# The five engines' loops over batches and feed-forward tiles, written out

## The chip, the cores and the metric

The kernel runs on one core of a Trainium2 chip. Its five engines each run an instruction stream of their own and meet only at semaphores: TensorE (PE in the profile, with its weight loads as PEld), VectorE (DVE), ScalarE (ACT), GpSimd (POOL) and SyncE (SP), which here only issues DMAs. The metric is the time of one execution on the device in microseconds (us); less is better.

## The reference, cut to what matters

One block of a transformer with modulation by `c`, for x of 8 batches, 512 tokens and 256 columns:

```python
mod = (_silu(c) @ wmod).reshape(8, 6, 1, -1)      # sa, ca, ga, sb, cb, gb
h = _layernorm(x) * (1 + ca) + sa
xn = layernorm(h) * gamma + beta                  # inside the attention
tok_k, tok_q, tok_v = split(xn @ w_tok.T, 3)      # 16 heads of 16 columns
attn = (tok_q @ tok_k.T + pos_q @ pos_k.T) / scale + bias_table[rel]
x = x + ga * (softmax(attn) @ tok_v)
h = _layernorm(x) * (1 + cb) + sb
gate, y = fp4_linear(h, w_gate), fp4_linear(h, w_up)     # 704 columns
x = x + gb * fp4_linear(_silu(gate) * y, w_down)
```

`fp4_linear` first rounds both its operands, in blocks of 16, to a scale times one of eight magnitudes.

## The kernel before

The program is written engine by engine; each engine has one function, and the order of its instructions is written by hand. There is no scheduler. All five functions have the same three parts.

**Preparation** (about the first 75 us): weights are loaded, transposed and rounded, tables of the position bias are made, and the first batch is normalised and projected.

**Attention**, about 75 to 640 us. A batch has 16 units (`UNITS`): four groups of four heads, times four tiles of 128 keys. `attend(b, u)` on each engine is its share of unit u of batch b:
- PE writes scores S to a bank for the row maxima (`scores`, L1732), four tiles to a unit and eight units (`LEAD`) ahead, and transposed scores (`score_T`, L1769), and multiplies exponentials by values (`weigh`, L1786).
- DVE takes the row maximum of each score tile (`maxima`, L1358; one is a custom instruction with a read of its accumulator) and adds the bias to two of the four heads (`add_bias`, L1384).
- ACT copies the other two heads' scores (`copy_middle`, L1075), and POOL adds their bias (L687); ACT takes the exponentials (L1067, L1089).
- One PSUM bank, `psM`, serves all small jobs in turn. `MISC_AT` gives each unit one: the next batch's tokens transposed (xT0 in unit 2, xT1 in unit 3), its queries and keys projected (p0 in unit 4, then p1 to p3), maxima transposed (m0 to m3), outputs (o0 to o3) and values (v0, v1).

So while batch b is attended, batch b+1 is projected, and batch b+2 is normalised (`prep`: DVE L1226, ACT L1081, POOL L641 to L655). Projected queries and keys go out to DRAM and come back in another layout. For group 0 the path is: ACT copies p0 twice (`evac_qk`, L982 and L984), POOL subtracts (`qk_low`, L661), SP stores (`qk_out`, L469), then SP first serves the row maxima of group 2 (`m_in`, L507, which waits for POOL's `m_low`, L672), and only then loads (`qk_in`, L455, four DMAs). PE's first score tile of the next batch waits for these four (`qk_loaded`, L1732, first tile of a group).

The loop over batches is a hardware loop (`Fori`) on every engine, from the unit at which that engine's window starts to the same unit one batch later: DVE's window goes from unit 3 to unit 18, which is unit 2 of the next batch. The loops run over batches 1 to 5 on SP, 0 to 5 on POOL, ACT and DVE, and 0 to 6 on PE. What comes before and after them, on DVE the window of batch 6 and then the last batch, is already written out one instruction after another.

**Feed-forward part**, about 680 us to the end: 32 tiles of 128 tokens, in `dve_step`, `pool_step` and so on, which work on several tiles at different depths. `steps` runs them for the four tiles of each batch: the first and last batch written out, and batches 1 to 6 in a `Fori` on every engine.

Inside a `Fori` the batch is a register. Each semaphore wait then compares with a register that is computed from it just before, as in

```python
def qk_out(b, g):
    wait(sp, qk_loaded[g], 64 * b)
    settled(sp)
    sp.wait_ge(split_lo, split(b, g) + 1)
```

and each DMA's address in DRAM is computed likewise. In the profile these are FUSED_REGOPS, ALU_OP and MOVE, on the engine's own sequencer. `settled` puts a bare instruction between two waits.

Of the kernel before, what the change touches and what calls it, by code (L numbers as in the profile page):

```python
# [40 lines left out]
B, S, D, H, DH = 8, 512, 256, 16, 16  # L41
# [28 lines left out]
def adaln_block(nc, x, gamma, beta, w_pos, w_tok, bias_t, bias_r, w_gate, w_up, w_down, c, wmod, pe_t, out):  # L70
    ctx = ExitStack()
    with ctx:  # L72
# [270 lines left out]
        def steps(eng, step):  # L343

            for j in range(QT):
                step(0, j, lambda d: j + d >= 0)
            with eng.Fori(1, B - 1) as i:
                for j in range(QT):
                    step(i, j, lambda d: True)
            for j in range(QT):  # L350
                step(B - 1, j, lambda d: j + d < QT)
# [51 lines left out]
        def _(sp):  # L403
# [143 lines left out]
            def sp_window(b, first, prep, last):  # L547
                if prep:
                    x_next(b + 2)
                    mod_rows_next(b + 2)  # L550
                if not first:
                    x1_out(b - 1)
                    sp.wait_ge(x1_stored, 16 * b)
                    settled(sp)
                sp.dma_start(XRES, x[b].rearrange("(t p) d -> p t d", p=P)).then_inc(xres_loaded, 16)
                if not first:
                    sp.wait_ge(fin_mul, NG * b)
                    settled(sp)
                sp.dma_start(GA, mod_d[b, 2 * D:3 * D].partition_broadcast(P)).then_inc(ga_loaded, 16)
                if not last:  # L560
                    qk_out(b + 1, 0)
                m_in(b, 2)
                if not last:
                    qk_in(b + 1, 0)
                    qk_out(b + 1, 1)
                    qk_in(b + 1, 1)
                m_in(b, 3)
                if not last:
                    qk_out(b + 1, 2)
                    qk_in(b + 1, 2)  # L570
                    qk_out(b + 1, 3)
                    m_in(b + 1, 0)
                    qk_in(b + 1, 3)
                    m_in(b + 1, 1)
# [1 line left out]
            sp.wait_ge(mods_stored, 32)  # L576
            sp.wait_ge(su_ready, 20)
            sp_window(0, True, True, False)
            with sp.Fori(1, B - 2) as b:
                sp_window(b, False, True, False)  # L580
            sp_window(B - 2, False, False, False)
            preparation_done(sp)
# [22 lines left out]
            def sp_step(i, j, inside):  # L605
# [7 lines left out]
                if inside(-QT):  # L613
                    store(i - 1, j)
                    res_in(i, j)
                    if j == QT - 2:
                        sp.wait_ge(f["yg"], t - 2)
                        settled(sp)
                        gate_in(i)

            steps(sp, sp_step)
            for j in range(QT):
                store(B - 1, j)
# [5 lines left out]
        def _(pool):  # L629
# [49 lines left out]
            def add_bias(b, u, heads=(1, 2)):  # L679

                g, kt = divmod(u, QT)
                n = b * UNITS + u
                y0 = P * kt
                for j in heads:
                    pool.wait_ge(st_copied, 2 * n + j)
                    p = middle(kt)[:, j - 1, :]
                    nc.gpsimd.tensor_tensor(p, p, H32[:, HG * g + j, y0:y0 + S][:, ::-1], ALU.add)\  # L687
                        .then_inc(biased_pool, 1)
# [96 lines left out]
            def window(b, prep):  # L785
                for u in range(4, 4 + UNITS):
                    attend(b, u, prep, False)
# [2 lines left out]
                pool.wait_ge(h_loaded[g], 16)  # L790
            for u in range(4):
                add_bias(0, u)
            with pool.Fori(0, B - 2) as b:
                window(b, True)
            window(B - 2, False)
            def f_rstd(t):
# [73 lines left out]
            def pool_step(i, j, inside):  # L870
# [14 lines left out]
                if inside(2):  # L885
                    f_xlow(t + 2, j % 2)

            steps(pool, pool_step)
            f_add(B - 1, 0)
            f_hround(TILES - 1, (TILES - 1) % 2)  # L890
# [5 lines left out]
        def _(act):  # L896
# [226 lines left out]
            def window(b, prep):  # L1123
                for u in range(2, UNITS + 2):
                    attend(b, u, False, prep)
# [3 lines left out]
                copy_middle(0, 0, j)  # L1129
            for u in range(2):  # L1130
                attend(0, u, False)
            with act.Fori(0, B - 2) as b:
                window(b, True)
            window(B - 2, False)
            def f_evac_xT(t, s):
# [50 lines left out]

            f_silu(0)
            steps(act, act_step)
            for t in (TILES - 2, TILES - 1):
                f_evac_hT(t, t % 2)  # L1190
# [3 lines left out]
        def _(dve):  # L1194
# [224 lines left out]
            def attend(b, u, prep, last):  # L1419
                nb, v, _ = unit(b, u)  # L1420
                kb, kg, tiles = group_tiles(b, u + LEAD)
                if last and u + LEAD >= UNITS:
                    tiles = []
                add_bias(nb, v, 0)
                maxima(kb, kg, tiles[0:2])
                for what, k, g, idx in uses(b, u - 1, last) if u > 2 else ():
                    if what == "o":
                        divide(k, g, idx)
                if not bias_on_pe(v, 1):
                    add_bias(nb, v, 1)  # L1430
                if late(nb, v):
                    add_bias_late(nb, v)
                if prep and u in (5, 16):
                    aggregate(2 * (b + 2) + (u == 16))
                if prep and u == 6:
                    shift_of(b, 0, (ln_xn, QT * (b + 2)))
                if prep and u == 17:
                    shift_of(b, 1, (ln_xhat, QT * (b + 3)))
                maxima(kb, kg, tiles[2:3])
                if prep:  # L1440
                    if u in (3, 4):
                        norm1_stats(b + 2, ALL[2 * (u - 3):][:2])
                    if u in (12, 15):
                        norm2_stats(b + 2, ALL[2 * (u == 15):][:2])
                maxima(kb, kg, tiles[3:4])

            def window(b, prep):
                for u in range(3, UNITS + 3):
                    attend(b, u, prep, False)

            for u in range(3):
                attend(0, u, False, False)
            with dve.Fori(0, B - 2) as b:
                window(b, True)
            window(B - 2, False)
            def f_stats(i, j):
# [150 lines left out]
        def _(pe):  # L1607
            pe.wait_ge(ident_made, 2)

            def su(n):  # L1610

                if n >= 7:
                    pe.wait_ge(su_evac, n - 6)
                return PS[:, n % 7, :]

            pe.wait_ge(s_wtok, 16)
            for kc in range(KC):
                for n, tiles in enumerate((range(4), range(4, 6))):
                    b = su(2 * kc + n)
# [4 lines left out]
            b = su(4)  # L1624
# [5 lines left out]
            for n in range(3):  # L1630
                b = su(5 + n)
# [5 lines left out]
            for kc in range(KC):  # L1637
                b = su(8 + kc)
# [4 lines left out]
            for g in range(NG):  # L1643
                b = su(10 + g)
# [194 lines left out]
            score_T(0, 0, 2)  # L1839
            for u in range(2):  # L1840
                attend(0, u, False)
            with pe.Fori(0, B - 1) as b:
                for u in range(2, UNITS + 2):
                    attend(b, u, False)

# [109 lines left out]
```

## Time and profile before

| | us |
|---|---|
| median of 3 runs | 969.52 (968.38, 969.52, 976.58) |
| the profiled execution, its own time | 974.38 |
| its span, first to last instruction | 972.6 |
| DVE busy in the span | 864.1 (89%) |
| PE busy | 798.7 (82%) |
| POOL busy | 767.7 (79%) |
| ACT busy | 646.5 (66%) |

The profiled execution lies 4.86 us above the median and 2.2 us under the slowest of the three runs; 1.8 us of its time lie outside the span. The share of busy time is an average over the three parts, which have different limits.

### The profile page before, as it was taken

The page shows a single profiled execution, that of the slowest core. Times are in us where ns is not written, and L with a number is a line of the kernel's source. Part 1 is how long each engine was busy: PE and PEld are TensorE (multiplying, and loading weights), DVE is VectorE, ACT ScalarE, POOL GpSimd, SP SyncE. Part 2 cuts the span into 40 slices and gives each one's busy share as a digit, 9 for nine tenths or more (in the row PEclk, how much of TensorE's full clock was granted, in tenths as well). Part 3 has the DMA queues.
Part 4 walks back from the last instruction along what each step waited for, and adds up shares of the span by engine and source line. Part 5 has one row for each costly group of instructions (what it writes and reads, how often), then busy time and mean ns, then how long its engine had stood idle before and what let it go on. Part 6 is the DMA issues. An engine that isn't in the chain of part 4 may idle for free. (4 is left out here: it accounts for less than half of the span.)

```text
span 972.6 us, 18186 instructions
## 1 busy us (share of the span) xinstructions
PE 798.7 (82%) x4020; PEld 348.4 (36%) x4020; DVE 864.1 (89%) x2114; ACT 646.5 (66%) x1219; POOL 767.7 (79%) x816
## 2 busy tenths in 40 slices
PE   3447889889879889879879889876798888888887
PEld 1223223323323323323323323222354555454554
DVE  3899979989888889889889989986999999999994
ACT  3442889989988989999989988855333333433332
POOL 2476679978878878979879977733789999999994
PEclk9876999999999999999999999989799999999999
DMA  8894212222222222222221222200211121211211
GB/s 299 282 257 156 62 45 67 78 71 66 77 71 66 77 71 66 77 72 64 79 79 56 67 70 65 82 12 6 71 39 44 65 59 38 65 59 38 65 34 49
DMA packets 58235, 76.90 MB, mean 79 GB/s; under 512 B 8168, under 2 KB 48752, under 8 KB 58176
## 3 DMA queue, kind: packets, MB, share of 16 engines
q1 hardware_dynamic: 53120, 63.74, 21.6%
q10 hardware_dynamic: 5056, 12.59, 3.5%
q14 instruction: 49, 0.40, 0.1%
q8 instruction: 10, 0.16, 0.1%
HBM read 58.08 MB, written 17.97 MB: 78 GB/s over the span
## 5 line engine op out<-in xcount | busy, mean ns | idle before, releaser
L1358 DVE CUSTOM_DVE_ANT_0 PS<-PS,arena 128x512 f32<-128x512 f32 x512 | 342.4, 708 | 2.7 <-PE PS L1732 2.2
L1732 PE MATMUL PS<-KS,QS 112*128 112x512 f16 x512 | 198.8, 396 | 47.6 <-DMA KS<-qk_d 26.8
L1067 ACT ACTIVATE PT<-PT 128x512 f32<-128x512 f32 (+1 forms) x288 | 206.4, 719 | 12.8 <-DVE PT L1384 11.5
L1384 DVE TENSOR_TENSOR PT<-PS,arena 128x512 f32<-128x512 f32 x224 | 153.4, 687 | 50.8 <-PE PS L1769 38.1
L1769 PE MATMUL PS<-QS,KS 114*128 114x512 f16 x512 | 166.5, 387 | 23.8 <-ACT PM L1075 10.6
L687 POOL TENSOR_TENSOR PT<-PT,arena 128x512 f32<-128x512 f32 x120 | 151.8, 1274 | 24.8 <-ACT PT L1075 24.6
L1786 PE MATMUL PS<-PT,Vc 128*32 128x512 f32 x768 | 139.0, 615 | 23.3 <-ACT OT L1064 13.4
L687 POOL TENSOR_TENSOR PM<-PM,arena 128x512 f32<-128x512 f32 x120 | 150.7, 1274 | 8.8 <-ACT PM L1075 8.8
L1863 PE MATMUL PS<-WGU,XnT 128*128 128x512 f16 (+1 forms) x576 | 123.9, 371 | 27.1 <-DVE arena L1565 25.0
L1732 PEld LDWEIGHTS PS<-KS,QS 112*128 112x128 f16 x512 | 49.7, 97 | 203.8 <-issue 94.6
L1901 PE MATMUL PS<-WDN,arena 128*128 128x256 f32 (+1 forms) x384 | 99.3, 388 | 3.3 <-ACT arena L1166 3.3
L1075 ACT ACTIVATE PT<-PS 128x512 f32<-128x512 f32 x120 | 71.4, 595 | 37.6 <-PE PS L1769 36.7
L1769 PEld LDWEIGHTS PS<-QS,KS 114*128 114x128 f16 x512 | 50.1, 98 | 109.7 <-issue 28.4
L1863 PEld LDWEIGHTS PS<-WGU,XnT 128*128 128x128 f16 x576 | 55.1, 99 | 93.5 <-POOL XnT L819 24.9
L1171 ACT ACTIVATE arena<-PS 128x704 f32<-128x704 f32 x32 | 24.2, 757 | 83.7 <-PE PS L1863 83.7
L1075 ACT ACTIVATE PM<-PS 128x512 f32<-128x512 f32 x120 | 70.8, 590 | 10.6 <-PE PS L1769 10.5
L1901 PEld LDWEIGHTS PS<-WDN,arena 128*128 128x128 f32 (+1 forms) x384 | 67.0, 189 | 21.7 <-issue 10.6
L1358 DVE DVE_READ_ACCUMULATOR2_ANT mx<- 128x1 f32 x512 | 71.9, 140 | 0.0
L1067 ACT ACTIVATE PM<-PM 128x1024 f32<-128x1024 f32 x64 | 67.2, 1050 | 2.5 <-DVE PM L1394 2.5
L1786 PE MATMUL PS<-PM,Vc 128*32 128x512 f32 x256 | 68.2, 612 | 0.0
L1185 ACT ACTIVATE arena<-arena 128x704 f32<-128x704 f32 x32 | 25.3, 790 | 59.7 <-POOL arena L855 59.7
L661 POOL TENSOR_TENSOR QHL<-QF,QHL 128x512 f16<-128x512 f32 x32 | 38.8, 1212 | 25.4 <-ACT QF L984 25.4
(167 smaller groups left out, 1513.6 us busy)
## 6 DMA issues: line engine op xcount, KB each, us to landing
qk_d<-QHL SPq DMA_DIRECT2D x32, 256.0 KB, 2.1
QS<-qk_d SPq DMA_DIRECT2D x64, 128.0 KB, 2.8
KS<-qk_d SPq DMA_DIRECT2D x64, 128.0 KB, 2.8
arena<-rows_h ACTq DMA_DIRECT2D x4, 1792.0 KB, 12.6
X<-x SPq DMA_DIRECT2D x8, 512.0 KB, 3.6
MODL<-mod_d SPq DMA_DIRECT2D x16, 256.0 KB, 3.6
wraw<-x SPq DMA_DIRECT2D x8, 512.0 KB, 3.6
x_d<-wraw SPq DMA_DIRECT2D x8, 512.0 KB, 2.9
```

The lines of the kernel that those rows point to most:

```text
L661: nc.gpsimd.tensor_tensor(QHL[:, g % 2, 1], QF[:, :], QHL[:, g % 2, 0], ALU.subtract).then_inc(split_lo, 1)
L687: nc.gpsimd.tensor_tensor(p, p, H32[:, HG * g + j, y0:y0 + S][:, ::-1], ALU.add)\
L1067: nc.scalar.activation(p, p, ACT.Exp).then_inc(done, 1)
L1075: nc.scalar.activation(middle(u % QT)[:, j - 1, :], psT[:, 2, :], ACT.Copy).then_inc(st_copied, 1)
L1185: nc.scalar.activation(f_hz, f_hn, ACT.Copy, scale=MAGIC).then_inc(f["hz"], 1)
L1358: nc.vector.tensor_tensor_reduce(out=score_bank(N_S * g + t), in0=score_bank(N_S * g + t), in1=G[:, HG * g + t // QT, x0:x0 + S][:, ::-1], ...
L1384: nc.vector.tensor_tensor(PT[:, u % 2, o, :], psT[:, o, :], H32[:, HG * g + OUTER[o], y0:y0 + S][:, ::-1], ALU.add)\
L1732: nc.tensor.matmul(score_bank(N_S * g + t), QS[0:ROWS_S, h, P * qt:P * (qt + 1)], KS[0:ROWS_S, h, :], start=True, stop=True).then_inc(s_re ...
L1769: nc.tensor.matmul(bank, KS[0:ROWS_ST, h, P * kt:P * (kt + 1)], QS[0:ROWS_ST, h, :], start=not (j in OUTER and bias_on_pe(u, o)), stop=Tru ...
L1786: last = nc.tensor.matmul(psO[32 * j:32 * (j + 1), :], Vc[:, kt, col:col + 32], p, start=(kt == 0), stop=(kt == QT - 1))
L1863: last = nc.tensor.matmul(gu[:, lo:hi], f_xqT[:, s, a, kc, :], WGU[:, b, kc, lo:hi], start=(n == 0), stop=(n == len(products) - 1))
L1901: last = nc.tensor.matmul(PS[:, 6 + s, 0:D], f_hT[0:rows, s, kc, :], WDN[0:rows, kc, :], start=(kc == 0), stop=(kc == KD - 1))
```

## The change

Six `Fori` loops become Python loops: the one in `steps`, which all five engines use for the feed-forward part, and one on each engine for the attention. The operations, their order on each engine, their operands and the counts that they wait for stay the same. The loop counters, the branches back and the register arithmetic go, and each wait compares with a constant. The program gets longer: DVE from 1403 instructions to 3301, PE from 1292 to 3781, ACT from 740 to 1650, POOL from 533 to 1196, SP from 371 to 652.

```diff
@@ def steps(eng, step):
             for j in range(QT):
                 step(0, j, lambda d: j + d >= 0)
-            with eng.Fori(1, B - 1) as i:
+            for i in range(1, B - 1):
                 for j in range(QT):
                     step(i, j, lambda d: True)
             for j in range(QT):
@@ SP
             sp_window(0, True, True, False)
-            with sp.Fori(1, B - 2) as b:
+            for b in range(1, B - 2):
                 sp_window(b, False, True, False)
             sp_window(B - 2, False, False, False)
@@ POOL
-            with pool.Fori(0, B - 2) as b:
+            for b in range(0, B - 2):
                 window(b, True)
             window(B - 2, False)
@@ ACT
-            with act.Fori(0, B - 2) as b:
+            for b in range(0, B - 2):
                 window(b, True)
             window(B - 2, False)
@@ DVE
             for u in range(3):
                 attend(0, u, False, False)
-            with dve.Fori(0, B - 2) as b:
+            for b in range(0, B - 2):
                 window(b, True)
             window(B - 2, False)
@@ PE
             for u in range(2):
                 attend(0, u, False)
-            with pe.Fori(0, B - 1) as b:
+            for b in range(0, B - 1):
                 for u in range(2, UNITS + 2):
                     attend(b, u, False)
```

Two places of it, in the order in which the engine's instructions stand. Waits that are instructions by themselves are not listed; ISA is the custom maximum and its read, or, alone on a line of another number, a group of register operations.

DVE before, the end of the attention loop's body: unit 2 of the next batch and the branch back.

```order
L1384 TENSOR_TENSOR PT<-PS,arena 128x512
L1355 REGISTER_ALU
L1358 ISA PS,mx<-PS,arena 128x512
L1358 ISA mx 128x1
L1355 REGISTER_ALU
L1358 ISA PS,mx<-PS,arena 128x512
L1358 ISA mx 128x1
L1453 REGISTER_ALU
L1453 COMPARE_AND_BRANCH
```

DVE after, at the same place: unit 2, and behind it the next unit 3.

```order
L1384 TENSOR_TENSOR PT<-PS,arena 128x512
L1358 ISA PS,mx<-PS,arena 128x512
L1358 ISA mx 128x1
L1358 ISA PS,mx<-PS,arena 128x512
L1358 ISA mx 128x1
L1384 TENSOR_TENSOR PT<-PS,arena 128x512
```

Nothing moved but the register operations and the branch, which are gone: the add of unit 3 stands right behind the maxima of unit 2.

SP before, in the loop: the store of group 0, the maxima of group 2, the loads of group 0.

```order
L467 ISA
L469 DMA qk_d<-QHL 128x2x512
L504 REGISTER_ALU
L507 DMA QS<-MH 1x16x128
L507 DMA QS<-ML 1x16x128
L492 ISA
L495 REGISTER_ALU
L455 DMA QS<-qk_d 32x1x2048
L455 DMA KS<-qk_d 32x1x2048
```

SP after, at the same place.

```order
L469 DMA qk_d<-QHL 128x2x512
L507 DMA QS<-MH 1x16x128
L507 DMA QS<-ML 1x16x128
L455 DMA QS<-qk_d 32x1x2048
L455 DMA KS<-qk_d 32x1x2048
```

The DMAs keep their order; the register operations between them are gone.

## Rows read from the trace of the kernel before

**Rows 1.** Busy us (instructions) by engine in two stretches; then clock, DMA share, GB/s.
```profile
430.10:502.10 72.00, 62.59 (x342) 23.11 (x340) 64.72 (x183) 65.76 (x119) 61.91 (x62) 1.00 0.23 72
749.90:929.30 179.40, 154.96 (x761) 91.05 (x760) 179.22 (x361) 67.38 (x140) 165.83 (x200) 1.00 0.18 54
```
**Rows 2.** DVE's waits, 180 to 560 us: total us, times, longest.
```profile
DVE PT L1384 <- PE PS L1769: 23.2, 31, 2.4
DVE PT L1384 <- issue: 11.9, 5, 2.5
```
**Rows 3.** DVE's sequencer at a loop top: count, ns, first and last start.
```profile
L1453 DVEq COMPARE_BRANCH  x1: 63/63/63, 475.0 to 475.0; - x1
L1453 DVEq FUSED_REGOPS  x1: 63/63/63, 478.9 to 478.9; - x1
```
**Rows 4.** DVE in order of time: start, duration, [idle before it]; three loop tops.
```profile
187.91 0.69 DVE L1384 TENSOR_TENSOR PT<-PS,arena 128x512 f32<-128x512 f32 x1 [2.06 <-issue]
...
407.23 0.69 DVE L1384 TENSOR_TENSOR PT<-PS,arena 128x512 f32<-128x512 f32 x1 [2.30 <-issue]
...
479.15 0.69 DVE L1384 TENSOR_TENSOR PT<-PS,arena 128x512 f32<-128x512 f32 x1 [2.51 <-issue]
```
**Rows 5.** ACT's copy L1075 behind those tops, and in batch 6.
```profile
191.50 0.60 ACT L1075 ACTIVATE PT<-PS 128x512 f32<-128x512 f32 x1 [0.26 <-PE PS L1769]
...
410.82 0.60 ACT L1075 ACTIVATE PT<-PS 128x512 f32<-128x512 f32 x1 [0.50 <-PE PS L1769]
...
482.74 0.60 ACT L1075 ACTIVATE PT<-PS 128x512 f32<-128x512 f32 x1 [0.71 <-PE PS L1769]
...
554.02 0.60 ACT L1075 ACTIVATE PT<-PS 128x512 f32<-128x512 f32 x1
```
**Rows 6.** DVE at batch 6's first maxima; PE's wait there, 75 to 640 us.
```profile
501.53 0.69 DVE L1384 TENSOR_TENSOR PT<-PS,arena 128x512 f32<-128x512 f32 x1 [2.09 <-PE PS L1769]
...
PE PS L1732 <- DMA KS<-qk_d: 14.3, 7, 2.7
```
**Rows 7.** ACT's second copy of p0, POOL's subtraction; loop, then batch 6.
```profile
489.59 0.70 ACT L984 ACTIVATE QF<-PS,svec_down 128x512 f32<-128x512 f32 x1
490.46 1.16 POOL L661 TENSOR_TENSOR QHL<-QF,QHL 128x512 f16<-128x512 f32 x1 [1.08 <-ACT QF L984]
...
560.88 0.70 ACT L984 ACTIVATE QF<-PS,svec_down 128x512 f32<-128x512 f32 x1
561.65 1.16 POOL L661 TENSOR_TENSOR QHL<-QF,QHL 128x512 f16<-128x512 f32 x1 [0.83 <-ACT QF L984]
```
**Rows 8.** SP: maxima of group 2, loads of group 0; loop, then batch 6.
```profile
494.66 0.53 SPq L507 DMA_DIRECT2D QS<-MH  x1
...
496.14 0.58 SPq L455 DMA_DIRECT2D QS<-qk_d  x1
...
565.44 0.51 SPq L507 DMA_DIRECT2D QS<-MH  x1
...
566.74 0.57 SPq L455 DMA_DIRECT2D QS<-qk_d  x1
```
**Rows 9.** DVE's first operation of three neighbouring feed-forward tiles, loop top before the second.
```profile
776.71 0.88 DVE L1565 SCALAR_TENSOR_TENSOR arena<-PS,arena 128x704 f32<-128x704 f32 x1
...
785.80 0.89 DVE L1565 SCALAR_TENSOR_TENSOR arena<-PS,arena 128x704 f32<-128x704 f32 x1
...
794.76 0.88 DVE L1565 SCALAR_TENSOR_TENSOR arena<-PS,arena 128x704 f32<-128x704 f32 x1
```
**Rows 10.** Instruction DMA in 190:545 us, the whole run, 640:750 us: packets, MB, share.
```profile
q14 instruction: 24, 0.20, 0.2%
...
q8 instruction: 10, 0.16, 0.1%
...
q8 instruction: 4, 0.07, 0.3%
```
**Rows 11.** Granted clock (third figure from the end) in one of three such stretches.
```profile
209.90:213.20 3.30, 3.30 (x9) 1.16 (x8) 2.00 (x5) 1.54 (x2) 1.27 (x1) 0.50 0.00 0
```

## The prediction

> **What bounds the kernel now.** I read the table of stretches first. In one period of the attention loop, 72.0 us, DVE is busy 64.7, ACT 65.8, PE 62.6 and POOL 61.9: four engines near their limit and none at it, so what a saved microsecond is worth depends on where in the period it falls [rows 1]. In the feed-forward loop DVE is busy 179.2 of 179.4 us [rows 1]: there it sets the pace alone. I then read DVE's waits. From 180 to 560 us it waits 23.2 us for PE's transposed scores, and 11.9 us in five pieces for "issue", that is, for nothing that another engine did [rows 2]. The five pieces lie at the five returns to the top of its loop. At one of them its sequencer branches back at 475.0 us and issues its next register operation only at 478.9 [rows 3], a hole of 3.9 us, of which 2.51 us show as idle time because two maxima were still queued [rows 4]. In this stretch 24 packets of instructions are fetched on q14 [rows 10]; I read the hole as DVE waiting for the code at the loop's top.
>
> **What ends the period.** The change touches waits, so the question is which chain carries them. At the end of each period PE's first score tile of the next batch waits for the loads of group 0 (seven waits, 14.3 us) and DVE for PE (2.09 us) [rows 6]. The loads hang on POOL's subtraction, that on ACT's copies of p0 in unit 4, and ACT arrives there through a run of work in which the copy L1075 is its only pause behind a loop top. So I do not count DVE's stall; I count what of it reaches ACT. The three loop tops shown have stalls of 2.06, 2.30 and 2.51 us [rows 4], and ACT's pause behind them is 0.26, 0.50 and 0.71 us [rows 5]: each time the stall less 1.80. In batch 6, where DVE's code is already written out, the same copy follows without a pause [rows 5]. The first 1.80 us of each stall are hidden, since ACT is then still busy with the centring of a batch and cannot give PE room to go on.
>
> **The change part by part.**
>
> 1. *The return to the loop's top on DVE, five times.* Bounds: nothing (if the wait for the loads takes it all back) and 11.9 us (if DVE were the only limit). Taken: 11.9 - 5 x 1.80 = 2.9 us, by the law of rows 4 and 5. What was hidden turns into waits of DVE for PE. DVE itself does not become late: it has 2.09 us to spare before the first maxima now and gains 2.51.
>
> 2. *Register operations ahead of POOL's subtraction.* In the loop L661 starts 0.17 us after ACT's copy ends (489.59 + 0.70 = 490.29, start 490.46); in batch 6, with constants, 0.07 us after (561.58, start 561.65) [rows 7]. The rest of the path to the loads follows at once. 0.10 us, in the six windows of POOL's loop: 0.6 us. Bounds 0 and 0.6.
>
> 3. *Register operations of SP between the maxima of group 2 and the loads.* 496.14 - 494.66 = 1.48 us in the loop, 566.74 - 565.44 = 1.30 us with constants [rows 8]: 0.18 us, in the five windows of SP's loop, 0.9 us. Bounds 0 and 0.9, since the landing of a DMA varies as much.
>
> 4. *The feed-forward loop's top.* Tiles follow each other after 785.80 - 776.71 = 9.09 us across a loop top and 794.76 - 785.80 = 8.96 us within [rows 9]. DVE never waits there, so the 0.13 us count in full: five returns, 0.65 us. Bounds 0 and 0.65.
>
> 5. *All other register operations and branches.* Nothing. On DVE, ACT and POOL they run on the sequencer while an operation of 0.6 to 1.2 us runs on the engine [rows 4, 5, 7], and apart from the five loop tops DVE has no idle time put to "issue" [rows 2]. If that cover went, some 0.1 us of each wait would show, as in part 2.
>
> 6. *Code that is now fetched once and run once.* The trace of before shows PE running its loops from what it had fetched: 10 packets on q8 in the whole run [rows 10]. PE's program goes from 1292 to 3781 instructions, so up to 29 packets, 19 more. A packet takes 0.3% of 16 engines x 110 us / 4 = 1.3 us [rows 10]. Bounds: 0 if fetched ahead, 19 x 1.3 = 25 us if PE stood still for each. I take 0: DVE, which must fetch its long loop body anew each time, stalls at the return and nowhere in the straight code behind it [rows 2].
>
> No wait is added, no step is moved past another, and no queue changes its order. The sum is 2.9 + 0.6 + 0.9 + 0.65 = 5.05 us, against the profiled execution's 974.38: 969.3 us. That execution lies 4.86 us above the median of before, 969.52, and I take the same off: **964.5 us**. Part of this distance may be the clock. In three stretches of 3.3 us the granted clock is 0.50, the lower level of 1.2 GHz, with PE busy throughout [rows 11]; each loses at most half of 3.3, 1.65 us, together 5 us. How many the changed kernel will have, nothing here tells.
>
> **The rivals.**
>
> *DVE's stall counts in full.* DVE has few pauses in the second half of a period, and the least idle time on average over the run; if the loads too were paced by DVE, each microsecond would come back: 974.38 - 11.9 - 0.6 - 0.9 - 0.65 = 960.3, less 4.86 is 955.5 us. Against it: ACT's pause is 1.80 us shorter than the stall three times out of three, and there is none where the stall is missing.
>
> *Nothing comes back in the attention.* Then the wait for the loads must be set by something that neither ACT nor SP speeds up, the DMAs' own time for instance. Only the feed-forward part gains: 974.38 - 0.65 - 4.86 = 968.9 us. For it: the 2.7 us for which PE waits there in the longest case are DMA. Against it: those DMAs are issued in a chain whose start moves by parts 1 to 3.
>
> *A return costs no more than its instruction.* The branch itself takes 63 ns [rows 3]. If the hole behind it had another reason, which the written-out code kept, part 1 would be worth 5 x 0.063 = 0.3 us and the time 974.38 - 0.3 - 2.15 - 4.86 = 967.1 us. Against it: batch 6 has no branch and no hole [rows 5]. The Trainium skill ("Advanced Engine Details and Errata", Control Flow Timing) gives about 108 ns for a compare-and-branch; by it part 1 would be 0.5 us and the time 966.8, an estimate, and the hole of 3.9 us speaks against that price on DVE.
>
> *Slower: PE stands still while its code arrives.* Place: each new packet on q8, above all in the attention, where PE has 62.6 us of work in 72. Price 1.3 us each, 25 us in all, so 964.5 + 25 = 989 us; from the fourth exposed packet on (5.05 / 1.3) the kernel is slower than before. For it: PE has never streamed its attention code. Against it: the four packets of 640 to 750 us came in straight code, and DVE's straight code shows no such idle time [rows 2].
>
> **How the numbers follow.** My forecast has 0.70; the full stall 0.12; nothing in the attention 0.09; the bare return 0.04; PE's fetches 0.05. The range: below, the forecast with no half-clock stretch where the median run had some, 964.5 - 5 = 959.5, and part of the way to 955.5, so 957; above, nothing in the attention and one half-clock stretch more, 968.9 + 1.65 = 970.5. About 1% is what a measurement of this kernel can tell from no change. Below 959.8 lie most of the full-stall case (0.11) and a small part of the forecast (0.04); above 979.2 the worse half of the fetch case (0.03); the rest is within 1%.
>
> **What would show it.** Right: no "issue" idle time of DVE in the attention; a period of about 71 us where the clock is full; DVE's waits for PE longer by some 1.5 us in each period, since 2.5 us of stall become 1.0 of time; ACT's copy L1075 without its pause at five places; L661 0.07 us after the copy, SP's loads 1.30 us after the maxima; a pitch of 8.96 us over all inner feed-forward tiles; near 29 packets on q8. Part 1 is wrong if the period falls by 2.5 us or more, or not at all. The forecast is wrong if PE or DVE shows new idle time put to "issue" at intervals that fit packets, or if more half-clock stretches come than before.

## The result and the profile after

| | before | after |
|---|---|---|
| median of 9 runs each, same chip | 971.38 us (968.38 to 976.58) | 964.59 us (962.15 to 967.03) |
| the profiled execution, its span | 974.38, 972.6 | 967.03, 965.2 |

The ratio is 0.993, with a 95% interval of 0.9903 to 0.9957: 0.7% faster. From profile to profile the span falls by 7.4 us. The landmarks are DVE's first maxima of each batch (L1358), the first of its two adds in unit 2 (L1384, called unit 2's add below), the end of its last maximum and the first operation of each feed-forward tile (L1565):

| stretch, us | before | after | gained | predicted |
|---|---|---|---|---|
| start to the first maxima of batch 1 | 138.29 | 138.31 | 0.0 | 0.1 |
| unit 2's add to the next batch's first maxima, batches 1 to 5 | 150.10 | 144.72 | 5.38 | 4.3 |
| the rest of the attention | 350.39 | 348.92 | 1.47 | 0 |
| end of the attention, first four feed-forward tiles | 75.16 | 74.29 | 0.87 | 0 |
| 24 inner feed-forward tiles | 215.36 | 215.71 | -0.35 | 0.65 |
| last four tiles | 43.28 | 43.27 | 0.0 | 0 |

The two stretches in which nothing was predicted differ mostly by the clock: between batches 1 and 7 before has three stretches of 3.4 us at a granted clock of 0.50 (1.2 GHz), at 1.1 to 1.6 us each, and after two; in the stretch from the end of the attention, before has 20.5 us at that clock and after 13.7. Both kernels have such stretches in places that vary, so I do not count these as part of what the change does. The stretches that had a price in the sum gain 5.0 us together (5.38 - 0.35), the others 2.3.

One full-clock period of the attention, and the inner feed-forward tiles, of the kernel after (busy us and instructions by engine, clock, DMA share, GB/s; they answer [rows 1]):

```profile
209.00:279.80 70.80, 62.55 (x342) 22.27 (x340) 65.06 (x183) 65.63 (x119) 61.81 (x62) 1.00 0.24 74
742.30:921.90 179.60, 154.89 (x760) 91.07 (x760) 178.51 (x360) 67.27 (x140) 166.62 (x200) 1.00 0.18 55
```

The period is 70.8 us for 72.0, with the same work. In the feed-forward part DVE now has 1.1 us of idle time in 179.6, where it had 0.2.

Waits of DVE and ACT after, 180 to 560 us (total us, times, longest), to be read with [rows 2]:

```profile
DVE PT L1384 <- PE PS L1769: 29.0, 42, 2.2
DVE PS L1358 <- PE PS L1732: 3.5, 12, 0.8
...
ACT PT L1075 <- PE PS L1769: 20.0, 20, 2.3
```

The same view of the kernel before has, besides [rows 2]:

```profile
DVE PS L1358 <- PE PS L1732: 2.2, 6, 0.8
...
ACT PT L1075 <- PE PS L1769: 25.0, 25, 2.8
```

DVE's five stalls for "issue" (11.9 us) are gone, and its waits for PE are 7.1 us longer (29.0 + 3.5 against 23.2 + 2.2), 1.4 us a period. ACT's copy L1075 waits 20 times instead of 25: the five that are missing are the five pauses behind a loop top. In order of time, DVE at the place where the loop's top was, ACT's copy behind it, POOL's subtraction, and SP (they answer [rows 4, 5, 7, 8]):

```profile
470.30 0.73 DVE L1358 CUSTOM_DVE_ANT_0 PS<-PS,arena 128x512 f32<-128x512 f32 x1
470.95 0.69 DVE L1384 TENSOR_TENSOR PT<-PS,arena 128x512 f32<-128x512 f32 x1
...
476.55 0.60 ACT L1075 ACTIVATE PT<-PS 128x512 f32<-128x512 f32 x1
...
483.40 0.70 ACT L984 ACTIVATE QF<-PS,svec_down 128x512 f32<-128x512 f32 x1
484.18 1.16 POOL L661 TENSOR_TENSOR QHL<-QF,QHL 128x512 f16<-128x512 f32 x1 [0.83 <-ACT QF L984]
...
488.37 0.51 SPq L507 DMA_DIRECT2D QS<-MH  x1
...
489.67 0.57 SPq L455 DMA_DIRECT2D QS<-qk_d  x1
```

Neither the add nor the copy has idle time ahead of it. L661 starts 0.08 us after L984 ends (0.17 before), and SP's loads start 1.30 us after the maxima (1.48). Counted from unit 2's add, POOL's subtraction comes 0.82 us earlier in this batch (17.58 against 18.40), the loads 1.02 and the next batch's first maxima 1.22.

Instructions fetched in the whole run after, from the page (packets, MB, share of 16 engines), to be read with [rows 10]:

```profile
q8 instruction: 33, 0.54, 0.2%
q14 instruction: 53, 0.43, 0.1%
```

PE takes its code in 33 packets (q8) instead of 10, and no wait for "issue" appeared on DVE, nor any stretch in which the period became longer. The idle time ahead of PE's weight loads that is put to "issue" is 257 us over the whole run, before as after. The other engines fetch 53 packets (q14), 49 before: what DVE fetched anew at each return it now fetches as new code.

### The profile page after: what moved, and what is told of

Same layout as the page of the kernel before. It is cut to its first block, busy times and chain, and to the rows that moved or that the text cites. A ratio compares the mean times of both kernels' runs of the same rounds, so it can differ in the third digit from the quotient of the medians.

```text
span 965.2 us, 15342 instructions
## 1 busy us (share of the span) xinstructions
PE 794.5 (82%) x4020; PEld 341.7 (35%) x4020; DVE 863.7 (89%) x2114; ACT 645.7 (67%) x1219; POOL 765.2 (79%) x816
## 4 chain that ended last, share of the span: by engine, by line
POOL 24%; PE 23%; ACT 19%; issue 16%; DVE 4%; SPq 2%; DMA 2%; POOLq 1%; DVEq 0%; ACTq 0%
PE PS L1786 6%; ACT PT L1067 6%; PE PS L1732 5%; PE PS L1769 5%; POOL arena L861 5%; POOL arena L855 3%; POOL arena L868 3%; POOL Vn L826 2%; POOL XnT L819 2%; DMA KS<-qk_d 2%; POOL Xn L814 2%; ACT PM L1067 2%; PE PS L1677 2%; ACT Xn L1081 2%; POOL XnT L799 2%
## 5 line engine op out<-in xcount | busy, mean ns | idle before, releaser
L1358 DVE CUSTOM_DVE_ANT_0 PS<-PS,arena 128x512 f32<-128x512 f32 x512 | 343.0, 708 | 4.8 <-PE PS L1732 3.8
L1384 DVE TENSOR_TENSOR PT<-PS,arena 128x512 f32<-128x512 f32 x224 | 153.5, 688 | 41.9 <-PE PS L1769 41.0
L687 POOL TENSOR_TENSOR PT<-PT,arena 128x512 f32<-128x512 f32 x120 | 151.5, 1272 | 20.5 <-ACT PT L1075 20.4
L1786 PE MATMUL PS<-PT,Vc 128*32 128x512 f32 x768 | 139.8, 622 | 24.5 <-ACT OT L1064 13.7
L1075 ACT ACTIVATE PT<-PS 128x512 f32<-128x512 f32 x120 | 71.4, 595 | 32.1 <-PE PS L1769 31.2
L1075 ACT ACTIVATE PM<-PS 128x512 f32<-128x512 f32 x120 | 70.7, 590 | 12.2 <-PE PS L1769 12.1
L1358 DVE DVE_READ_ACCUMULATOR2_ANT mx<- 128x1 f32 x512 | 72.1, 141 | 0.0
L661 POOL TENSOR_TENSOR QHL<-QF,QHL 128x512 f16<-128x512 f32 x32 | 39.4, 1232 | 25.8 <-ACT QF L984 25.8
```

The costliest lines, as they stand in the source:

```text
L661: nc.gpsimd.tensor_tensor(QHL[:, g % 2, 1], QF[:, :], QHL[:, g % 2, 0], ALU.subtract).then_inc(split_lo, 1)
L1075: nc.scalar.activation(middle(u % QT)[:, j - 1, :], psT[:, 2, :], ACT.Copy).then_inc(st_copied, 1)
L1358: nc.vector.tensor_tensor_reduce(out=score_bank(N_S * g + t), in0=score_bank(N_S * g + t), in1=G[:, HG * g + t // QT, x0:x0 + S][:, ::-1], ...
L1384: nc.vector.tensor_tensor(PT[:, u % 2, o, :], psT[:, o, :], H32[:, HG * g + OUTER[o], y0:y0 + S][:, ::-1], ALU.add)\
L1786: last = nc.tensor.matmul(psO[32 * j:32 * (j + 1), :], Vc[:, kt, col:col + 32], p, start=(kt == 0), stop=(kt == QT - 1))
```

## The experiments

Each ran together with the kernel before on one chip; that kernel's medians were 974.57 us (19 runs; e1 to e8) and 973.26 to 973.91 (11 to 23 runs; e9 to e12).

**e1: DVE's attention loop alone.** Theory A is part 1 of the prediction, the stall less 1.80 us; the rival counts the stall in full.

```diff
 # the kernel before
-            with dve.Fori(0, B - 2) as b:
+            for b in range(0, B - 2):
```

> The kernel before with DVE's attention loop alone written out; all other loops stay. If what counts of each stall is what reaches ACT (stall less 1.80 us): no idle time of DVE put to issue at the five loop tops, no pause before ACT's copy L1075 there, POOL's L661 still 0.17 us after ACT's copy, SP's loads still 1.48 us after the maxima; the way from the add of unit 2 to the next batch's first maxima 29.4 us instead of 30.1, together 2.9 us less, and feed-forward tiles still 8.95 us within and 9.08 across a loop top. If DVE's stall counts in full: 27.6 us on that way and 11.9 us less in all. If the loads take it back: nothing.

969.26 us, ratio 0.9938 (0.9915 to 0.9961). The way from unit 2's add to the first maxima is 29.3 to 29.5 us in the batches with a full clock (30.1 before, 28.9 after), ACT's five pauses are gone, L661 still starts 0.17 us late and SP's loads 1.5 us after the maxima. The full-stall rival, which needs 27.6, falls. The time fell by more than the 2.9 us expected (3.8 to 8.3 by its interval); the profiled run had 53 us at a granted clock of 0.50 where before has 73, so it is the way from add to maxima, and not the time, that tests the theory.

**e2: everything but DVE's attention loop.** DVE's hole stays, so its stalls and ACT's pauses should stay too.

```diff
 # the kernel after
-            for b in range(0, B - 2):
+            with dve.Fori(0, B - 2) as b:
```

> The changed kernel with DVE's attention loop kept as a loop. If the register operations of POOL and SP give 0.10 and 0.18 us to each batch by themselves: the five stalls of DVE stay at 2.1 to 2.5 us and ACT's pauses at 0.3 to 0.7, L661 starts 0.07 us after the copy, the loads 1.30 us after the maxima, and the way to the next batch's first maxima is 29.8 us instead of 30.1; 1.5 us less in the attention. If they are hidden: 30.1, nothing. Feed-forward tiles at 8.99 us as in the changed kernel.

968.36 us, ratio 0.9917 (0.9886 to 0.9948): as fast as the whole change, within the intervals. The stalls did not stay. DVE's waits of e2, 180 to 560 us:

```profile
DVE PT L1384 <- issue: 9.3, 5, 2.0
```

Each is now 1.70 to 2.00 us, and ACT's pauses behind them are 0.06, 0, 0, 0.21 and 0.12 us: the law "stall less 1.80" holds, but the stall itself had shrunk by 0.5 us although DVE's code was as before. What is different near the return is SP: written out, it issues the next loads of x and of the modulation rows 2.4 and 1.7 us ahead of DVE's branch, 1.4 to 1.9 and 0.7 to 1.3 us ahead of it before. The new theory: DVE's fetch of its loop top shares the DMA engines with these loads, and ends later the more of them is still to come.

**e9: SP's attention loop alone.**

```diff
 # the kernel before
-            with sp.Fori(1, B - 2) as b:
+            for b in range(1, B - 2):
```

> The kernel before with SP's attention loop alone written out. In the run with everything but DVE written out DVE's stalls were 1.7 to 2.0 us, not 2.1 to 2.5, though its loop stood as before. If the hole waits behind the loads of x and of the modulation rows, which SP issues 1.4 to 1.9 us ahead of DVE's branch in the kernel before and 2.4 us ahead there: SP issues them 2.3 us ahead here too, the hole goes from 3.5 to 3.9 us down to 3.1 to 3.4, ACT's pauses fall from 0.3 to 0.7 us to under 0.25, and with SP's own 0.18 us to each batch the attention is 3 to 4 us shorter, though DVE's code is untouched. If the shorter hole came of ACT's, POOL's or PE's loops being gone: holes of 3.5 to 3.9 us as before and 0.9 us less.

968.37 us, ratio 0.9959 (0.9936 to 0.9982). SP's two loads of e9 in order of time, then DVE's sequencer at the loop top behind them (count, ns, first and last start):

```profile
465.66 0.52 SPq L430 DMA_DIRECT2D X<-x  x1
466.28 0.44 SPq L423 DMA_DIRECT2D MODL<-mod_d  x1
...
L1453 DVEq COMPARE_BRANCH  x1: 63/63/63, 468.0 to 468.0; - x1
L1453 DVEq FUSED_REGOPS  x1: 63/63/63, 471.4 to 471.4; - x1
```

The same loads in the kernel before, ahead of the branch at 475.0 in [rows 3]:

```profile
473.38 0.40 SPq L430 DMA_DIRECT2D X<-x  x1
474.01 0.36 SPq L423 DMA_DIRECT2D MODL<-mod_d  x1
```

The load of x leaves 2.4 us ahead of the branch instead of 1.7, and the hole is 3.3 us instead of 3.9 (3.1 to 3.3 in all five). DVE's stalls sum to 9.3 us again, ACT's pauses to 0.36 us in five batches (2.91 before), and unit 2's add to the first maxima takes 146.9 us over batches 1 to 5 for 150.1. A change on SP alone, which touches nothing on DVE, takes away what part 1 had put down to DVE's own loop.

**e10: the loads moved away, all loops kept.** The load of x goes half a batch earlier, that of the modulation rows some 11 us later, so that nothing travels when DVE branches.

```diff
 # the kernel before
 def sp_window(b, first, prep, last, ahead=False):
-                if prep:
+                if first:
                     x_next(b + 2)
-                    mod_rows_next(b + 2)
...
+                if prep:
+                    mod_rows_next(b + 2)
...
+                if ahead:
+                    x_next(b + 3)
```

> The kernel before, with all its loops, but SP issues the load of the next x half a batch earlier and that of the modulation rows some 11 us later, so that neither is under way when DVE branches back. (The last turn of SP's loop is written out, since it has no load to issue.) If the hole waits behind these loads: it falls to some 2.7 to 3.0 us, DVE's stall to 1.3 to 1.6, ACT's pauses go, and 2.9 us are gained without writing DVE's loop out. If the hole has nothing to do with them: 3.5 to 3.9 us as before.

969.17 us, ratio 0.9969 (0.9948 to 0.999). DVE's sequencer at one loop top of e10, and its waits, 180 to 560 us (four lines were added, so 1453 is 1457 here and 1384 is 1388):

```profile
L1457 DVEq COMPARE_BRANCH  x1: 63/63/63, 471.2 to 471.2; - x1
L1457 DVEq FUSED_REGOPS  x1: 63/63/63, 474.0 to 474.0; - x1
...
DVE PT L1388 <- issue: 7.3, 5, 1.6
```

With no load in flight the hole is 2.8 us (3.0 once), the stalls 1.39 to 1.63 us, and ACT has no pause at any of the five tops: all stalls lie under 1.80. Unit 2's add to the first maxima takes 147.1 us over the five. The loads' share in the hole is shown, 0.6 to 1.1 us of 3.5 to 3.9.

The traces also show what the hole holds. DMA packets by queue (packets, MB, share of 16 engines): the kernel before from DVE's branch to 477.0 us, then from 477.0 to 478.9; then e10 from its branch at 471.2 to 474.0, with no packet but this one:

```profile
q1 hardware_dynamic: 609, 0.73, 99.7%
...
q1 hardware_dynamic: 14, 0.01, 1.6%
q14 instruction: 1, 0.01, 1.0%
...
q14 instruction: 1, 0.01, 0.9%
```

Each hole of before, e2, e9 and e10 has exactly one packet of instructions, of 8 KB. It starts 1.0 to 1.3 us after the branch in e10, 1.3 to 1.5 in e2 and e9 and 1.6 to 2.2 in before, where the loads fill the DMA engines until about then, and DVE goes on 1.0 to 1.6 us after the packet's end. So the hole is the fetch of the loop's top, and what the loads put off is its start.

**e5 and e6: the stall put back in doses.** Instructions that only wait for what has long happened, at the place where DVE's loop top was, batches 1 to 5.

```diff
 # the kernel after; 30 in e5, 60 in e6
+                for _ in range(60 if 1 <= b <= 5 else 0):
+                    dve.wait_ge(svec_made, 4)
+                    settled(dve)
```

> The changed kernel with 30 instructions that only wait, on a count long reached, on DVE's sequencer where the loop's top was, in batches 1 to 5: about 0.1 us each, a hole of some 3 us, of which some 1.6 us should show as idle time. If the first 1.80 us of such a stall are hidden behind ACT: no pause before ACT's copy L1075, and the way from the add of unit 2 to the next batch's first maxima stays 28.9 us. If DVE's time counts in full: 30.5 us there.

> The same with 60 such instructions: a hole of some 6 us, idle time some 4.6 us. If the first 1.80 us are hidden: ACT's pauses in units 3 and 4 some 2.8 us in all, and 31.7 us to the next batch's first maxima instead of 28.9. If DVE's time counts in full: 33.5 us.

Waits of DVE and ACT in e6, 180 to 560 us (three lines were added, so 1769 is 1772):

```profile
DVE PT L1384 <- issue: 12.7, 5, 2.7
...
ACT PT L1075 <- PE PS L1772: 24.0, 25, 2.6
```

A dose was smaller than reckoned, so both expectations of the idle time missed in size. e5 has stalls of 0.29 us (0.64 once) and no pause of ACT: 968.51 us in one run, and 29.0 to 29.3 us from the add to the first maxima (28.8 to 29.2 after); its loads start when they do after, so the difference lies in their landing. e6 has 2.71, 2.35, 2.61, 2.71 and 2.36 us of stall, and ACT's pauses are 0.82, 0.47, 0.82, 0.82 and 0.47: the stall less 1.79 to 1.89, five times out of five, with 25 waits of ACT again. Against the kernel after, the five ways from add to maxima are 4.0 us longer, for pauses of 3.4. What reaches ACT reaches the end of the period. One run of 966.76 us cannot show 4 us in the time.

**e3: the feed-forward loops alone.**

```diff
 # the kernel before, def steps
-            with eng.Fori(1, B - 1) as i:
+            for i in range(1, B - 1):
```

> The kernel before with the feed-forward loop alone written out on all engines. The changed kernel's tiles take 8.99 us throughout where the loop's took 8.95 within and 9.08 across a top. If that comes of the written-out feed-forward code itself, this kernel shows 8.99 too, 24 tiles take 215.7 us against 215.4, and the time is that of before within 1 us. If it comes of something in the attention (a shifted phase), 8.95 throughout and 0.7 us less.

973.61 us, ratio 0.9989 (0.9965 to 1.0012): no difference. The pitch, from one tile's first operation to the next tile's, is 8.99 us, and 24 tiles take 215.97 us, 215.36 before. So it is the written-out loop itself that is slower within than the loop was: 8.99 for 8.95 at three tiles of four, 0.12 us, which eats the 0.09 us won at each fourth (9.08 to 8.99).

**e4: two waits of ACT swapped.** The kernel after at one feed-forward tile, in order of time, DVE's first operation of two tiles at both ends:

```profile
778.13 0.88 DVE L1565 SCALAR_TENSOR_TENSOR arena<-PS,arena 128x704 f32<-128x704 f32 x1
...
779.25 0.62 POOL L814 TENSOR_TENSOR Xn<-Xn,XnT 128x256 f32<-128x256 f32 x1
...
779.84 0.52 DVE L1512 TENSOR_SCALAR arena<-arena 128x704 int32<-128x704 int32 x1
779.97 0.42 ACT L1147 ACTIVATE Xn<-Xn 128x256 f32<-128x256 f32 x1 [0.15 <-POOL Xn L814]
780.41 0.29 DVE L1512 TENSOR_SCALAR Xn<-Xn 128x256 int32<-128x256 int32 x1
...
787.12 0.88 DVE L1565 SCALAR_TENSOR_TENSOR arena<-PS,arena 128x704 f32<-128x704 f32 x1
```

The same tile in the kernel before:

```profile
777.84 0.62 POOL L814 TENSOR_TENSOR Xn<-Xn,XnT 128x256 f32<-128x256 f32 x1
...
778.42 0.52 DVE L1512 TENSOR_SCALAR arena<-arena 128x704 int32<-128x704 int32 x1
778.49 0.42 ACT L1147 ACTIVATE Xn<-Xn 128x256 f32<-128x256 f32 x1
778.94 0.29 DVE L1512 TENSOR_SCALAR Xn<-Xn 128x256 int32<-128x256 int32 x1
```

ACT's L1147 (`f_xlift`) starts 0.10 us after POOL's L814 ends in the kernel after (779.25 + 0.62 = 779.87, start 779.97) and 0.03 us before the change; DVE's second L1512 reads its result, so DVE has 0.05 us of idle time in each tile (779.84 + 0.52 = 780.36, start 780.41), where it had none. As built, the activation has two waits. In the loop the early one (`f["xc"]`) sat on the register operation ahead of it and the late one (`f["xn"]`) on the activation. With constants there is no register operation: the late one became an instruction of its own (in the trace, an event instruction of L1145 just ahead of L1147) and the activation carries the early one. The tiles that the kernel before already ran written out show it too: in tiles 3 to 5 and 31 its L1147 starts 0.09 us after POOL's end, so the trace of before could have told. e4 swaps the two in the source.

```diff
 # the kernel after, f_xlift
-                wait(act, f["xc"], t)
                 act.wait_ge(f["xn"], t + 1)
+                wait(act, f["xc"], t)
```

> The changed kernel with the two waits ahead of ACT's L1147 in the other order, so that the one that comes last (POOL's L814) stands at the operation itself and not at an instruction ahead of it. If the 60 ns by which ACT starts L1147 later in the changed kernel are the hop from that instruction to the operation: L1147 starts 30 ns after L814 ends instead of 90, DVE's pause of 55 ns ahead of L1512 goes, tiles take 8.95 us throughout, and 1.0 us is gained against the changed kernel. If the 8.99 us come of fetching straight code, nothing changes.

The same tile in e4, in order of time:

```profile
778.73 0.62 POOL L814 TENSOR_TENSOR Xn<-Xn,XnT 128x256 f32<-128x256 f32 x1
...
779.33 0.52 DVE L1512 TENSOR_SCALAR arena<-arena 128x704 int32<-128x704 int32 x1
779.39 0.42 ACT L1147 ACTIVATE Xn<-Xn 128x256 f32<-128x256 f32 x1
779.84 0.29 DVE L1512 TENSOR_SCALAR Xn<-Xn 128x256 int32<-128x256 int32 x1
```

The activation starts 0.04 us after POOL's end and DVE does not wait. The pitch is 8.94 us throughout and 24 tiles take 214.63 us, 1.1 less than after. The time, 968.82 us (ratio 0.9938, 0.9909 to 0.9967), cannot tell this 0.1% from nothing; the trace can.

**e7 and e8: the length of a loop's body, on another engine.** SP's feed-forward loop, 48 instructions, is padded with waits that are long fulfilled, to 229 and 385. DVE's attention body has 378, its feed-forward body 132, ACT's attention body 227.

```diff
 # the kernel before; 45 in e7, 84 in e8
+                for _ in range(0 if isinstance(i, int) else 84):
+                    sp.wait_ge(mods_stored, 32)
+                    settled(sp)
```

> The kernel before, with SP's feed-forward loop body lengthened by 180 instructions that only wait on a count long reached, to 229 instructions. If the hole at a loop's top comes of a body too long for what the engine holds, and ACT's 227 in the attention still fit: SP's return stays at 0.3 us from the branch to the next instruction. If any longer body costs a fetch: about 2 us or more. Time of the kernel as before, since SP has slack there.

> The same with 336 such instructions, a body of 385, about that of DVE's attention loop (378). If the length of the body makes the hole, on whatever engine: SP's return takes 2 to 4 us, each time. If it is something of DVE alone: 0.3 us.

SP's sequencer at one loop top of e8, and the instruction packets from 785.6 to 788.2 us:

```profile
L347 SPq COMPARE_BRANCH  x1: 50/50/50, 785.6 to 785.6; - x1
L347 SPq MOVE  x1: 34/34/34, 788.2 to 788.2; - x1
...
q14 instruction: 1, 0.01, 0.9%
```

With 229 instructions SP goes on 0.28 to 0.34 us after the branch, as before the padding; with 385 after 2.6 to 2.7 us, at all five returns. Each of e8's five holes has one packet of instructions, which starts 1.0 to 1.2 us after the branch; no return of e7 has one. ACT's body of 227 returns in 0.24 to 0.28 us in before. So on these engines the hole is a matter of the body's length and not of DVE, and rival "a return costs no more than its instruction" fails by its premise. Length is not all: PE's attention body has 438 instructions and returns in 0.27 to 0.30 us in before. One run each took 975.0 and 978.26 us, where before took 968.64 to 978.05; the 24 tiles took 215.3 and 215.4 us, as before.

**e11: the swap, and group 0's loads ahead of group 2's maxima on SP.** After the change PE still waits for the loads at the end of each period.

```diff
 # the kernel after with e4's swap, sp_window
                     qk_out(b + 1, 0)
+                    qk_in(b + 1, 0)
                 m_in(b, 2)
                 if not last:
-                    qk_in(b + 1, 0)
```

> The changed kernel with the two waits ahead of L1147 swapped, and SP's four loads of group 0 issued ahead of the row maxima of group 2. What is left at the end of each period is DVE's wait of 1.8 us for these loads. If they are what it waits for: they start 1.8 us earlier after the batch's units 2, the wait shrinks to 0.3 us or less, each period takes 1.3 to 1.8 us less, some 10 us in seven periods and 1 us in the feed-forward part, 954 to 956 us. If the maxima of group 2, now 2 us later, are then late for the scores of unit 8: half of that or nothing.

963.19 us, ratio 0.9913 (0.9882 to 0.9943), far less than expected. PE's waits for DMAs, 180 to 560 us, of after and then of e11:

```profile
PE PS L1732 <- DMA KS<-qk_d: 8.4, 5, 1.9
```

```profile
PE PS L1769 <- DMA QS<-ML: 8.1, 5, 1.9
```

The loads left 2.0 us earlier (21.07 for 23.06 us after unit 2's add), but the maxima 1.8 us later (23.59 for 21.77; the 2.3 us in the expectation of e12 is wrong), and PE's transposed scores of unit 8 need those at nearly the same moment. The way from add to maxima is 28.8 us for 28.9: the wait changed its name.

**e12: group 2's maxima on ACT's queue.** With e4's swap and e11's loads, so that neither transfer stands behind the other.

```diff
 # e11; sp_window, then ACT's attend behind the two copies
-                m_in(b, 2)
+                if v == 6:
+                    act.wait_ge(m_lo, nb * NG + 3)
+                    for r, t in ((ROWS_S, MH), (ROWS_S + 1, ML)):
+                        dst = QS[r:r + 1, HG * 2:HG * 3, :].rearrange("p h (t n) -> p (h t) n", n=P)
+                        act.dma_start(dst, t[:, :]).then_inc(m_loaded, 16)
```

> The code after, with the two waits of f_xlift swapped, and with the row maxima of group 2 stored by ACT's queue instead of SP's, in unit 6 behind ACT's second copy of the middle heads; SP then goes on from the store of group 0 straight to its loads. In the run before this one the loads started 2.0 us earlier, but the first maxima of a batch came only 0.1 us earlier, because the maxima of group 2 left SP 2.3 us later and PE's transposed scores of unit 8 waited for them, 8.1 us over five batches. Theory (two transfers share one queue, and PE needs both at the same time): ACT issues the maxima about 0.8 us later than SP did, the loads start at 21.1 us after unit 2's add, PE's waits for either fall under 0.5 us each, the way from unit 2's add to the next batch's first maxima goes from 28.8 to 27.3 to 27.8, some 7 us over the batches, 956 to 958 us. Rival (ACT pays: its two issues hold up its next exponential by about a microsecond, and PE with it): 28.3 to 29, 961 to 964 us.

961.67 us, ratio 0.9881 (0.9845 to 0.9917), the lowest of all, though its interval overlaps that of after. ACT's two issues and PE's wait in e12, in order of time, then PE's waits for DMAs, 180 to 560 us (four lines were added, so 1769 is 1773):

```profile
485.13 0.54 ACTq L1098 DMA_DIRECT2D QS<-MH  x1
485.70 0.61 ACTq L1098 DMA_DIRECT2D QS<-ML  x1
...
488.30 0.39 PE L1773 MATMUL PS<-QS,KS 114*128 114x512 f16 x1 [1.25 <-DMA QS<-ML]
...
PE PS L1773 <- DMA QS<-ML: 8.6, 6, 1.5
```

The way from add to maxima is 28.5 to 28.7 us, not 27.3 to 27.8. The maxima's second half is issued at 485.70, 23.1 us after the add, 0.8 us later than in the kernel after, as expected; but it lands in 2.5 us, where on SP's queue, ahead of the loads, it took 1.7. Queue and company changed together here, so which of them made the landing longer is not shown; in e11, on SP's queue behind the loads, the first half took 2.2 us and the second 1.7. ACT also stands 0.6 to 0.7 us for its issues. Of the 1.8 us by which the loads leave earlier in this batch, PE gives 1.25 back, waiting for the maxima.

## Why the prediction was right, and where it was not

The forecast was 964.5 us, the median is 964.59. Some of that closeness is luck: I took off 4.86 us for the distance of the profiled execution from the median of three; over the nine runs beside the changed kernel it is 3.0 us, so the kernel gained 6.8 us of median where the sum said 5.05, and the two misses, 1.9 and 1.7 us, cancel. Within the sum, too, two misses cancel: the attention gained 5.38 us for 4.3, and the feed-forward tiles lost 0.35 for 0.65 gained.

1. *DVE's loop top: the mechanism holds, its address does not.* ACT's pauses in before sum to 2.91 us (0.26, 0.73, 0.71, 0.50, 0.71), the 2.9 us of the sum, and all are gone after. The law, stall less 1.80, held in e2 and e6 as well, at 1.79 to 1.89. That DVE waits for code is shown by the packet in each hole. But I took the hole of 3.9 us for DVE's own. Up to 1.1 us of it is the wait behind SP's loads, and in these five places that is what lifts the stall well above 1.80: e10 removes the pauses, and e9 all but 0.36 us of them, while DVE's loop stands. Writing out SP's loop buys most of the 2.9 us that DVE's buys, and both together buy them once; in e2, with SP's done, 0.39 us of pauses is left for DVE's, which no time here can tell from nothing. The reason that the prediction gives for the hidden 1.80 us, the centring on ACT, was not tested: e5 and e6 bear out the size alone.

2. *POOL's subtraction: right,* 0.09 us a batch for 0.10.

3. *SP's loads: right,* 0.18 us a batch (1.48 to 1.30). The landing that followed was 0.2 us shorter as well in the batch shown (6.0 us from the first load to the first maxima, 5.8 after), which nothing in the sum foresaw; over the five batches it is 0.8 of the 1.1 us by which this stretch beat the 4.3. What shortens it was not tested.

4. *The feed-forward loop's top: missed.* The step said 8.96 us for all inner tiles and 0.65 us gained; the tiles took 8.99 and lost 0.35. The returns did get cheaper (9.08 to 8.99 at each fourth tile), but the other three quarters went from 8.95 to 8.99. e3 shows that this comes with the written-out loop, e4 that it is the place of one wait.

5. *"All other register operations: nothing": missed at one of them.* I asked whether their time was hidden and not what they carried. The one in front of `f_xlift` held a wait, and with it gone the late wait lost its place on the activation. This is the cause of step 4's miss, 1.1 us. The Trainium skill ("Perfetto Trace Analysis", Per-engine timelines) says that an instruction of DVE or ACT is pushed into a wait queue with its wait, while the sequencer goes on to the next, whereas a sequencer instruction waits on the sequencer itself; a wait in an instruction of its own thus puts the decoding of the activation behind it. The traces agree: 0.10 us from POOL's end with the late wait apart, 0.03 to 0.04 with it on the activation.

6. *PE's code: no price, as taken.* The packets were 33, four more than reckoned, and not one shows as a wait.

Of the rivals, the full stall falls by e1 and e6, and the bare return by e1, where the stalls went with DVE's loop, and by e8 on SP. "Nothing in the attention" fell with the period of 70.8 us. That DVE waits for code at its loop's top is borne out by e7, e8 and the packets; the Trainium skill ("Runtime: NRT & Kernel Launch", Instruction fetch mechanics) states the rule, that a taken branch to a place outside the two pages which the engine holds must first fetch the target's page. The traces agree: the bodies of 227 (ACT) and 229 (SP) instructions return without a hole and without a packet, those of 378 (DVE) and 385 (SP) with one packet of 8 KB in each hole.

## What to carry to other kernels

A stall at a loop's top is worth what is left of it where it meets the chain that ends the period, so look for the pause on the next engine before adding up the stalls, and ask what else uses the DMA engines when a long loop returns: moving a load can be worth as much as writing out the loop. When register operations or loops go, look in the built program at which wait now stands on the operation itself; the one that comes last belongs there. A wait that vanishes when one transfer is put ahead of another often comes back under the other's name.

## What the runs showed of the hardware

- A return to the top of a loop of 378 or 385 instructions on DVE or SP took 2.8 to 3.0 us from branch to next instruction with no load in flight (DVE in e10), 2.6 to 2.7 us beside SP's own feed-forward transfers, 0.24 MB in the hole (SP in e8), 3.1 to 3.4 us with loads of 768 KB issued 2.4 and 1.7 us ahead (e2, e9), and 3.5 to 3.9 us with the same loads issued less than 2 us ahead (before). Each such hole has one instruction packet of 8 KB. With 229 instructions or fewer ACT, POOL, SP and DVE took 0.15 to 0.35 us, and PE with 438 took 0.27 to 0.30 us (before).
- A late wait in an instruction of its own ahead of an activation cost 0.06 us more than the same wait on the activation (e4).
- A transfer of 4 KB landed 1.7 us after its issue on SP's queue ahead of group 0's loads (after) and 2.1 to 2.5 us after it on ACT's queue beside them (e12).
